# Splits of the head weights, Q and the values stored as neighbouring pairs (high, low) instead of as two planes

## The diff under test

The tile `w_sp` (head weights) had one plane of all high parts and one of all low parts; now each element's high and low part are neighbours, 8 bytes from one element to the next. `qk` is cut in two tiles: `q_sp`, with high and low as neighbours, and `k_sp`, in two planes as before. `val_sp` has high and low as neighbours too. Every write and read of these tiles follows. A weight load of a high or a low part thus reads every second fp32r element, and the instructions of ScalarE, GpSimd and VectorE that write a part write every second element. The number, order, shape and waits of all instructions are those of before. The sizes of the tiles together are unchanged.

```diff
--- before.py
+++ after.py
@@ -65,16 +65,17 @@
         ident = sb("ident", [P, P])
         ones = sb("ones", [P, P], f32r)
         w_raw = sb("w_raw", [P, 2, 3, NK * DH])
-        w_sp = sb("w_sp", [P, 2, 2, 3, NK * DH], f32r)
+        w_sp = sb("w_sp", [P, 2, 3, NK * DH, 2], f32r)
         wo_raw = sb("wo_raw", [P, 2, D])
         wo_sp = sb("wo_sp", [P, 2, 2, D], f32r)
-        qk = sb("qk", [P, 2, 2, 2, SQ], f32r)
+        q_sp = sb("q_sp", [P, 2, SQ, 2], f32r)
+        k_sp = sb("k_sp", [P, 2, 2, SQ], f32r)
         E = sb("E", [P, 2, NT, SQ])
         acc = sb("acc", [P, 2, OWN])
         acc_sp = sb("acc_sp", [P, 2, OWN], f32r)
         v_sb = sb("v_sb", [P, 2, OWN])
         val = sb("val", [P, OWN])
-        val_sp = sb("val_sp", [P, 2, OWN], f32r)
+        val_sp = sb("val_sp", [P, OWN, 2], f32r)
         squares = sb("squares", [P, NTO, D])
         mem = sb("mem", [M, D])
         mem_sp = sb("mem_sp", [M, 2, D], f32r)
@@ -354,7 +355,7 @@
 
             def w_low(h, c):
                 pool.wait_ge(w_hi, 3 * h + c + 1)
-                low(w_sp[:, h % 2, LO, c], w_raw[:, h % 2, c], w_sp[:, h % 2, HI, c]).then_inc(w_split, 1)
+                low(w_sp[:, h % 2, c, :, LO], w_raw[:, h % 2, c], w_sp[:, h % 2, c, :, HI]).then_inc(w_split, 1)
 
             def wo_low(h):
                 pool.wait_ge(wo_hi, h + 1)
@@ -372,9 +373,9 @@
                 pool.wait_ge(val_ready, h + 1)
 
                 wait(pool, o_done, h)
-                high(val_sp[:, HI], val[:, :]).then_inc(val_hi, 1)
+                high(val_sp[:, :, HI], val[:, :]).then_inc(val_hi, 1)
                 pool.wait_ge(val_hi, h + 1)
-                low(val_sp[:, LO], val[:, :], val_sp[:, HI]).then_inc(val_split, 1)
+                low(val_sp[:, :, LO], val[:, :], val_sp[:, :, HI]).then_inc(val_split, 1)
 
             def inverse_roots(dst, src, done):
                 nc.gpsimd.tensor_tensor(dst, src, minus_half[:, 0:src.shape[1]], ALU.pow).then_inc(done, 1)
@@ -442,21 +443,21 @@
             def project(c, h, dst, at):
                 pe.wait_ge(w_split, 3 * h + c + 1)
                 for k in range(NK):
-                    mm = halves(dst, lambda f: w_sp[:, h % 2, f, c, k * DH:(k + 1) * DH],
+                    mm = halves(dst, lambda f: w_sp[:, h % 2, c, k * DH:(k + 1) * DH, f],
                                 lambda f: xT[:, f, k, at], k == 0, k == NK - 1)
                 return mm
 
             def first_part(c, dst, at, fw, fx, start, stop):
 
                 for k in range(NK):
-                    mm = nc.tensor.matmul(dst, w_sp[:, 0, fw, c, k * DH:(k + 1) * DH], xT[:, fx, k, at],
+                    mm = nc.tensor.matmul(dst, w_sp[:, 0, c, k * DH:(k + 1) * DH, fw], xT[:, fx, k, at],
                                           start=start and k == 0, stop=stop and k == NK - 1)
                 return mm
 
             def scores(h, t):
                 def part(fq, fk, start, stop):
-                    return nc.tensor.matmul(score_bank(h, t)[:, :], qk[:, h % 2, 0, fq, t * P:(t + 1) * P],
-                                            qk[:, h % 2, 1, fk, :], start=start, stop=stop)
+                    return nc.tensor.matmul(score_bank(h, t)[:, :], q_sp[:, h % 2, t * P:(t + 1) * P, fq],
+                                            k_sp[:, h % 2, fk, :], start=start, stop=stop)
 
                 if h == 0 and t < NTO:
                     pe.wait_ge(q_own_split, 1)
@@ -503,7 +504,7 @@
                 pe.wait_ge(val_split, h + 1)
                 pe.wait_ge(wo_split, h + 1)
                 for t in range(NTO):
-                    mm = halves(out_ps[t][:, :], lambda f: val_sp[:, f, t * P:(t + 1) * P],
+                    mm = halves(out_ps[t][:, :], lambda f: val_sp[:, t * P:(t + 1) * P, f],
                                 lambda f: wo_sp[:, h % 2, f], h == 0, False)
                 mm.then_inc(o_done, 1)
 
@@ -706,7 +707,7 @@
                 if h >= 2:
 
                     act.wait_ge((q_proj, k_proj, v_proj)[c], h - 1)
-                nc.scalar.activation(w_sp[:, h % 2, HI, c], w_raw[:, h % 2, c], ACT.Copy).then_inc(w_hi, 1)
+                nc.scalar.activation(w_sp[:, h % 2, c, :, HI], w_raw[:, h % 2, c], ACT.Copy).then_inc(w_hi, 1)
 
             def wo_high(h):
                 act.wait_ge(wo_loaded[h % 2], 16 * (h // 2 + 1))
@@ -724,11 +725,11 @@
                 act.wait_ge(q_proj, h + 1)
 
                 wait(act, s_done, (h - 1) * NT)
-                nc.scalar.activation(qk[:, h % 2, 0, HI], q_ps[:, :], ACT.Copy, scale=SCALE).then_inc(q_hi, 1)
+                nc.scalar.activation(q_sp[:, h % 2, :, HI], q_ps[:, :], ACT.Copy, scale=SCALE).then_inc(q_hi, 1)
 
             def k_high(h):
                 act.wait_ge(k_proj, h + 1)
-                nc.scalar.activation(qk[:, h % 2, 1, HI], k_ps[:, :], ACT.Copy).then_inc(k_hi, 1)
+                nc.scalar.activation(k_sp[:, h % 2, HI], k_ps[:, :], ACT.Copy).then_inc(k_hi, 1)
 
             def copy_values(h):
                 act.wait_ge(v_proj, h + 1)
@@ -750,7 +751,7 @@
             w_high(0, K)
             w_high(0, V)
             act.wait_ge(q_own_proj, 1)
-            nc.scalar.activation(qk[:, 0, 0, HI, own], q_own_ps[:, 0:OWN], ACT.Copy, scale=SCALE).then_inc(q_own_hi, 1)
+            nc.scalar.activation(q_sp[:, 0, own, HI], q_own_ps[:, 0:OWN], ACT.Copy, scale=SCALE).then_inc(q_own_hi, 1)
             x_high(2)
             x_high(3)
             w_high(1, Q)
@@ -758,7 +759,7 @@
             k_high(0)
             w_high(1, K)
             act.wait_ge(q_proj, 1)
-            nc.scalar.activation(qk[:, 0, 0, HI, rest], q_rest_ps[:, 0:OWN], ACT.Copy, scale=SCALE).then_inc(q_hi, 1)
+            nc.scalar.activation(q_sp[:, 0, rest, HI], q_rest_ps[:, 0:OWN], ACT.Copy, scale=SCALE).then_inc(q_hi, 1)
             w_high(1, V)
             for h in range(LAST):
                 ahead = h + 2 < NH
@@ -872,13 +873,13 @@
 
             def q_low(h):
                 dve.wait_ge(q_hi, h + 1)
-                nc.vector.scalar_tensor_tensor(qk[:, h % 2, 0, LO], q_ps[:, :], SCALE,
-                                               qk[:, h % 2, 0, HI].bitcast(fp32), ALU.mult, ALU.subtract)\
+                nc.vector.scalar_tensor_tensor(q_sp[:, h % 2, :, LO], q_ps[:, :], SCALE,
+                                               q_sp[:, h % 2, :, HI].bitcast(fp32), ALU.mult, ALU.subtract)\
                     .then_inc(q_split, 1)
 
             def k_low(h):
                 dve.wait_ge(k_hi, h + 1)
-                nc.vector.tensor_tensor(qk[:, h % 2, 1, LO], k_ps[:, :], qk[:, h % 2, 1, HI].bitcast(fp32),
+                nc.vector.tensor_tensor(k_sp[:, h % 2, LO], k_ps[:, :], k_sp[:, h % 2, HI].bitcast(fp32),
                                         ALU.subtract).then_inc(k_split, 1)
 
             def maximum(h, t):
@@ -916,12 +917,12 @@
 
             def values_high(h):
                 wait(dve, o_done, h)
-                nc.vector.tensor_tensor(val_sp[:, HI], v_sb[:, h % 2], colsum_bank(h), ALU.mult).then_inc(val_hi, 1)
+                nc.vector.tensor_tensor(val_sp[:, :, HI], v_sb[:, h % 2], colsum_bank(h), ALU.mult).then_inc(val_hi, 1)
 
             def values_low(h):
                 dve.wait_ge(val_hi, h + 1)
                 dve.wait_ge(val_ready, h + 1)
-                nc.vector.tensor_tensor(val_sp[:, LO], val[:, :], val_sp[:, HI].bitcast(fp32), ALU.subtract)\
+                nc.vector.tensor_tensor(val_sp[:, :, LO], val[:, :], val_sp[:, :, HI].bitcast(fp32), ALU.subtract)\
                     .then_inc(val_split, 1)
 
             def constants():
@@ -959,18 +960,19 @@
             dve.wait_ge(w_hi, K + 1)
 
             dve.wait_ge(w_split, 1)
-            nc.vector.tensor_tensor(w_sp[:, 0, LO, K], w_raw[:, 0, K], w_sp[:, 0, HI, K].bitcast(fp32), ALU.subtract)\
+            nc.vector.tensor_tensor(w_sp[:, 0, K, :, LO], w_raw[:, 0, K], w_sp[:, 0, K, :, HI].bitcast(fp32),
+                                    ALU.subtract)\
                 .then_inc(w_split, 1)
             dve.wait_ge(q_own_hi, 1)
-            nc.vector.scalar_tensor_tensor(qk[:, 0, 0, LO, own], q_own_ps[:, 0:OWN], SCALE,
-                                           qk[:, 0, 0, HI, own].bitcast(fp32), ALU.mult, ALU.subtract)\
+            nc.vector.scalar_tensor_tensor(q_sp[:, 0, own, LO], q_own_ps[:, 0:OWN], SCALE,
+                                           q_sp[:, 0, own, HI].bitcast(fp32), ALU.mult, ALU.subtract)\
                 .then_inc(q_own_split, 1)
             x_low(2)
             x_low(3)
             k_low(0)
             dve.wait_ge(q_hi, 1)
-            nc.vector.scalar_tensor_tensor(qk[:, 0, 0, LO, rest], q_rest_ps[:, 0:OWN], SCALE,
-                                           qk[:, 0, 0, HI, rest].bitcast(fp32), ALU.mult, ALU.subtract)\
+            nc.vector.scalar_tensor_tensor(q_sp[:, 0, rest, LO], q_rest_ps[:, 0:OWN], SCALE,
+                                           q_sp[:, 0, rest, HI].bitcast(fp32), ALU.mult, ALU.subtract)\
```

## The program it belongs to

```python
x = x + attn(layernorm(x), w_qkv, w_o)

qkv = jnp.einsum('bsh,hf->bsf', x, w_qkv)          # 512 -> 3 * 16 * 128
q, k, v = (qkv[:, :, 0], qkv[:, :, 1], qkv[:, :, 2])
...
scores = jnp.einsum('bhqd,bhkd->bhqk', q, k) / jnp.sqrt(jnp.float32(D_HEAD))
probs = jax.nn.softmax(scores, axis=-1)
values = jnp.einsum('bhqk,bhkd->bhkd', probs, v)    # column sums of probs, times v
out = jnp.einsum('bsf,fh->bsh', values, w_o)

x = x + xattn(layernorm(x), memory, mask)
x = x + ffn(layernorm(x), W, bias, rw1, rb1, rw2, rb2, A, B, gates)
```

## Baseline

| what | value |
|---|---|
| median of 3 runs | 226.82 us (226.04 to 253.4) |
| the profiled execution, its own time | 225.75 us |
| its span, slowest core | 224.2 us (cores 223.0 to 224.2) |
| granted TensorE clock, cores 0 to 5 / 6 / 7 | 1.000 / 0.988 / 0.990 of full speed |
| instructions | 4345, of them 1114 matmuls and 1114 weight loads |

### One profiled run, no edit

One profiled execution on the slowest core, in us unless ns is written; L12 is line 12 of the kernel. 1 busy time (PEld: TensorE's weight loads), 2 busy tenths in 40 slices (PEclk: granted clock), 3 DMA queues, 4 the chain that ended last, 5 costly groups with the idle time before them and its releaser, 6 DMA issues.

```text
span 224.2 us, 4345 instructions; the slowest of 8 cores (223.0 to 224.2 us)
## 1 busy us (share of the span) xinstructions
PE 216.5 (97%) x1114; PEld 182.2 (81%) x1114; DVE 144.6 (65%) x324; ACT 121.6 (54%) x275; POOL 137.9 (62%) x146
## 2 busy tenths in 40 slices
PE   7699999999999999999999999999999999998995
PEld 6488888888887888888888888888888888676894
DVE  1764866565798686756675757565757568468553
ACT  2446757474709675756575757575756455134300
POOL 1445496867567879797969686868696923010400
PEclk9999999999999999999999999999999999999987
DMA  5944405677818070615141425152410100000002
GB/s 130 279 153 143 143 14 121 203 200 202 233 38 239 4 187 16 174 43 150 47 142 47 143 52 136 46 147 49 138 45 4 43 7 0 0 3 0 3 3 94
DMA packets 7609, 21.42 MB, mean 96 GB/s; under 512 B 1632, under 2 KB 2016, under 8 KB 7456
## 3 DMA queue, kind: packets, MB, share of 16 engines
q1 hardware_dynamic: 7296, 21.13, 33.5%
q10 hardware_dynamic: 288, 0.00, 0.1%
HBM read 20.61 MB, written 0.52 MB: 94 GB/s over the span
## 4 chain that ended last, share of the span: by engine, by line
PE 87%; DVE 5%; issue 2%; ACT 2%; DMA 1%; POOL 1%; DVEq 0%; ACTq 0%; POOLq 0%
PE score_ps L458 19%; PE k_ps L429 6%; PE k_ps L430 6%; PE k_ps L431 6%; PE q_ps L430 6%; PE q_ps L429 6%; PE q_ps L431 6%; PE out_ps L429 3%; PE out_ps L430 3%; PE out_ps L431 3%; PE vc_ps L431 3%; PE vc_ps L430 3%; PE vc_ps L429 3%; DMA x_rows<-in_x 1%; PE k_ps L452 1%
## 5 line engine op out<-in xcount | busy, mean ns | idle before, releaser
L353 POOL TENSOR_TENSOR w_sp<-w_raw,w_sp 128x512 fp32r<-128x512 f32 x47 | 62.7, 1340 | 7.2 <-ACT w_sp L709 3.4
L886 DVE TENSOR_REDUCE negm<-score_ps 128x1 f32<-128x512 f32 x63 | 43.0, 690 | 34.1 <-PE score_ps L458 33.7
L743 ACT ACTIVATE E<-score_ps,negm 128x512 f32<-128x512 f32 x63 | 43.3, 690 | 28.2 <-DVE negm L886 28.1
L458 PE MATMUL score_ps<-qk 128*128 128x512 f32 x189 | 48.6, 392 | 0.4 <-ACT E L743 0.4
L458 PEld LDWEIGHTS score_ps<-qk 128*128 128x128 f32 x189 | 34.3, 188 | 7.4 <-issue 1.0
L905 DVE SCALAR_TENSOR_TENSOR acc<-E,rz,acc 128x256 f32<-128x256 f32 x45 | 27.8, 618 | 8.2 <-DVE rz L893 8.2
L709 ACT ACTIVATE w_sp<-w_raw 128x512 fp32r<-128x512 f32 x48 | 29.9, 624 | 3.8 <-DMA w_raw<-in_w_first 3.8
L350 POOL TENSOR_TENSOR acc_sp<-acc,ones 128x256 fp32r<-128x256 f32 x15 | 9.2, 615 | 27.4 <-DVE acc L905 27.4
L430 PE MATMUL q_ps<-xT,w_sp 128*128 128x512 f32 x60 | 23.5, 392 | 0.0
L429 PE MATMUL q_ps<-xT,w_sp 128*128 128x512 f32 x60 | 23.5, 392 | 0.0
L431 PE MATMUL q_ps<-xT,w_sp 128*128 128x512 f32 x60 | 23.4, 389 | 0.0
(11 more groups left out here) (212 smaller groups left out, 425.1 us busy)
## 6 DMA issues: line engine op xcount, KB each, us to landing
w_raw<-in_wqkv SPq DMA_DIRECT2D x15, 768.0 KB, 6.0
wo_raw<-in_wo SPq DMA_DIRECT2D x16, 256.0 KB, 2.8
x_rows<-in_x SPq DMA_DIRECT2D x4, 256.0 KB, 4.5
W_raw<-in_WT SPq DMA_DIRECT2D x1, 1024.0 KB, 8.6
w_raw<-in_w_first SPq DMA_DIRECT2D x3, 256.0 KB, 7.0
xaw_raw<-in_xaw SPq DMA_DIRECT2D x1, 640.0 KB, 6.5
BT_raw<-in_BT SPq DMA_DIRECT2D x1, 512.0 KB, 6.5
bias_b<-in_bias SPq DMA_DIRECT2D x1, 256.0 KB, 4.4
```

The costliest lines, as they stand in the source:

```text
L353: return nc.gpsimd.tensor_tensor(dst, src, hi.bitcast(fp32), ALU.subtract)
L458: return nc.tensor.matmul(score_bank(h, t)[:, :], qk[:, h % 2, 0, fq, t * P:(t + 1) * P], qk[:, h % 2, 1, fk, :], start=start, stop=stop)
L743: nc.scalar.activation(E[:, h % 2, t], score_bank(h, t)[:, :], ACT.Exp, bias=negm[:, h % 2, t:t + 1], accum_out=zsum[:, h % 2, t:t + 1])\
L886: nc.vector.tensor_reduce(negm[:, h % 2, t:t + 1], score_bank(h, t)[:, :], AX.X, ALU.max, negate=True).then_inc(max_ready, 1)
```

## Forecast, written ahead of the run

TensorE was taken to bound the kernel in all fifteen head rounds. 226.8 us, plus 0, plus up to 0.4 us for GpSimd's first w_sp instruction, gave a forecast of 227.0 us, range 225.0 to 233.0.

## Timing with the edit

Change in run time: +1.4%.

| kernel | median us | ratio to before, 95% interval |
|---|---|---|
| before | 226.43 | |
| after | 229.26 (228.28 to 229.47) | 1.0136 [1.0113, 1.016] |

The kernel became about 3 us slower. Seven of its eight spans are 226.5 to 227.3 us and the slowest is 227.5 us, against 223.0 to 224.2 us; the granted TensorE clock is the same (0.998 to 1.000 on cores 0 to 5, 0.99 on cores 6 and 7). The counts of instructions on every engine are those of before.

A forecast was written before the change was run, and what follows sets the result against it.

The forecast's parts named there:

- TensorE bounds the kernel: In all fifteen head rounds TensorE sets the time: busy 97% of the span, with 87% of the chain that ended last.
- The producers are off the path: Writers of the changed tiles do not hold TensorE up; GpSimd is 62% busy, with 86 us idle to absorb 19 more.
- The 0.227 and 0.12 us steps should stay: 512- and 256-column matmul starts keep their spacing, adding 0 us, if loads at 8 bytes are as fast as dense ones.
- the first low part of GpSimd: GpSimd's first w_sp instruction, before head 0's matmuls, is the only one that could show, by about 0.4 us.
- The slower side: Stepped weight loads slow TensorE, in a strong form (about 257 us) or a milder one (235.6); slower by over 2%: chance 0.22.
- The milder of the two slower cases: On each of 880 weight loads 10 ns is not hidden, giving 235.6 us; no chance of its own.
- The strong form: 128-column loads need 232 ns, too long for 0.12 us matmuls: 27 us there, about 257 us in all; no own chance.

## Looking back

### Why the prediction was right in its verdict, and where it missed

The main cause, stated outright: a weight load of 128 fp32r columns at a step of 8 bytes takes 194 ns instead of 188, and the step from one 512-column matmul to the next grows with it, from 227 to 233 ns. A head round has 24 such matmuls in the Q and K projections, 12 in the scores and 6 in the output projection, 42 in all. Five of them, the first of the Q projection, took 0.232 us already before and did not grow; 37 x 15 rounds x 6 ns = 3.3 us. The slowest core's span grew by 3.3 us, and the 512-column steps, compared one by one, by 3.3 us. With only the loads changed to a step of two, on dense planes with dense writes, the kernel took 228.93 us against 226.08 (ratio 1.014), as much as the whole change (1.0136). With pairs and stepped writes kept and only the loads made dense again it took 225.97 us (1.0012).

- **That TensorE bounds the kernel, so that only its steps count: right.** TensorE keeps 97% of the span and 87% of the chain in both kernels. This is why 6 ns in a step of 227 shows in the total at all.
- **"The producers are off the path": right, and shown.** ScalarE's high parts of the weights went from 624 to 664 ns, GpSimd's low parts from 1340 to 1353 ns. With these writes in place and dense loads the kernel ran in the time of before. For GpSimd, the Trainium skill, page "GPSIMD Engine Reference", section "Performance pitfalls for Q7 kernels", has a penalty begin for reads at steps above 8 bytes; its stepped reads here are at 8 bytes, and the 1% by which its instructions grew agrees.
- **"The 0.227 and 0.12 us steps should stay": wrong for the first, right for the second.** This is the step of the prediction that failed. It was stated on a condition, "if a load at a step of 8 bytes is as fast as a dense one", and the load took 194 ns for 188. The sum had 0 for TensorE and, with up to 0.4 us for the first low part of GpSimd, came to 227.0 us; TensorE's term measured 3.3 us, and the kernel took 229.26 us. That this stayed within 2% and within the range of 225 to 233 us is due to the small size of the cost, not to the mechanism foreseen. The 256-column step did stay at 120 ns, and with the V projections' loads alone at a step of two the kernel took 226.49 us (1.0002).
- **The slower side: the form was right, the sizes too large for this step.** The milder of the two slower cases, 10 ns not hidden on each of 880 loads (235.6 us), has the mechanism that came, but its cost of 8.8 us is well over twice the measured one: it is 6 ns on about 555 steps. The strong form, a load that takes twice as long per column and no longer fits under 256-column matmuls at 232 ns each (257 us in all), did not happen at 8 bytes. It is what happens at 16: with the weights and most of Q loaded at a step of four elements a load took 310 ns, the 256-column step was 233 ns, and the kernel took 257.86 us.

The Trainium skill, page "Advanced Engine Details and Errata", section "Memory Cachelines", says that SBUF has lines of 16 bytes and that at least two hits on a line are needed to absorb the latency of an access. By that, a load at a step of 8 bytes hits each line twice, and it grew by 6 ns; at 16 bytes it hits each line once, and it grew by 122 ns. These sizes agree with the rule, except that 6 ns are not fully nothing in a kernel bound by its matmuls.

What stays open is why these 6 ns are paid under 512-column matmuls and not under 256-column ones, although the loads grew by 4 to 6 ns under both, and why the first five steps of a Q projection, at 0.232 us, do not pay them. No run tried other lengths of the moving operand, and no view shows which part of a step grew.

### What to carry to other kernels

Keep the elements of a weight load neighbours when matmuls fill the time. A step of 8 bytes cost 2.6% of most 512-column steps (227 to 233 ns) and nothing measurable in the 256-column ones here; a step of 16 bytes made the 256-column matmuls twice as slow and the kernel 14% slower. To see whether a slowdown comes from a tile's readers or its writers, put the new access pattern on the one side alone: two runs did it here, and with busy shares nearly unchanged and no new wait, the step between the starts of equal matmuls is the line to read.

### What was not expected of the hardware

- A change of how a hidden load reads can show in the matmul steps above it: the load ends before its matmul starts (194 ns within a step of 233), and yet the step grew by as much as the load.
- The cost is very uneven in the step: 6 ns a load at 8 bytes, 122 ns at 16. Between 8 and 16 bytes the loss of the whole kernel goes from 1.4% to 14%.
- ScalarE's fp32r writes of 128x512 at a step of 8 bytes take 664 ns against 624 dense, while VectorE's low part of Q took 681 against 680 and was not touched by it.
